# A decoder layer with its self-attention products in parts of the array, fp32 keys and values, and every engine's order rewritten

## The edit

The self-attention's scores are made from plain fp32 arrays, by matmuls that use 32 of the 128 rows of the array, four of them on different rows and into four banks; its values by matmuls that write 32 of the 128 columns, four side by side into one bank. The masks are written to the banks ahead of the scores. Of the 8 transposed tiles 4 are copied by ScalarE, where VectorE copied all 8. Keys and values of the cross-attention are made in plain fp32, straight from the loaded weights, of which all four pairs have buffers of their own; the high and low parts of those weights and of the context are gone. The queries are multiplied by their norm before they are transposed, by VectorE, in place of a plain copy by ScalarE; the bias of the softmax is then the maximum itself. Of Wo, chunks 2 and 3 of the last group are used in plain fp32, all others in high and low parts. Wq and Wo have two raw buffers each, as before. The loop over the groups is written out on every engine, in a new order, with which engine splits which chunk; so are the loads.

```diff
-MADE = ((0, 0), (0, 1), (1, 0), (1, 1), (0, 2), (1, 2), (0, 3), (1, 3))
+MADE = ((0, 0), (0, 1), (0, 2), (0, 3), (1, 0), (1, 1), (1, 2), (1, 3))
+BUFFERS = {"wq": 2, "wo": 2}
+PLAIN = {"wq": ((),) * XKVH, "wo": ((), (), (), (), (), (), (), (2, 3))}
...
-        raw_wkv = [sb(f"raw_wkv{i}", [P, 2, C, 2 * XD]) for i in range(2)]
-        wkv = [split(f"wkv{i}", [P, 2, C, 2 * XD]) for i in range(2)]
+        wkv = [sb(f"wkv{i}", [P, 2, C, 2 * XD]) for i in range(PAIRS)]
...
-            def scores(n):
...
-                split_matmuls(pe, bank[:], [(a_qT[0][:, g, :], a_qT[1][:, g, :], *keys)], stop=False)
-                pe.matmul(bank[:], ident16[:], mask[:].rearrange("p t s -> p (t s)"), start=False, stop=True).then_inc(as_ps, 1)
+            def scores(b, g):
+                pe.wait_ge(aqT_ok, b + 1)
+                pe.wait_ge(akb_ok, 1)
+                for r in range(4):
+                    rows = slice(32 * r, 32 * (r + 1))
+                    mm = pe.matmul(a_ps_s[r][:, 2 * g * S:2 * (g + 1) * S], a_qT[rows, 2 * b + g, :],
+                                   a_kb[rows].rearrange("p i s -> p (i s)"), start=False, stop=g == 1)
+                    if g == 1:
+                        mm.then_inc(as_ps, 1)
...
-            def values(n):
...
-                for h in range(4):
-                    head = 4 * half + h
-                    mm = pe.matmul(ps_o[:, g * S:(g + 1) * S], a_v[:, head * P:(head + 1) * P], a_pT[n % 2][:, h, :],
-                                   start=n == 0 and h == 0, stop=n == TILES - 1 and h == 3)
+            def values(b):
...
+                for i in range(2):
+                    for r in range(4):
+                        mm = pe.matmul(ps_o[32 * r:32 * (r + 1), 2 * b * S:2 * (b + 1) * S], a_v[:, 2 * r + i, :],
+                                       a_pT[b][:, r].rearrange("p (g i) s -> p g i s", i=2)[:, :, i, :], start=i == 0, stop=i == 1)
                 mm.then_inc(apv_ps, 1)
...
-                    mm = split_matmuls(pe, kv_bank(n)[:].rearrange("p (h w) -> p h w", h=2),
-                                       [(hi[:, c, :], lo[:, c, :], wkv[i % 2][0][:, :, c, :], wkv[i % 2][1][:, :, c, :])],
-                                       start=c == 0, stop=c == C - 1)
+                mm = pe.matmul(kv_bank(n)[:].rearrange("p (h w) -> p h w", h=2), rows[:, c, :], wkv[i][:, :, c, :],
+                               start=c == 0, stop=c == C - 1)
...
-                dve.tensor_tensor(bias[:, two], neg_max[:, two], q_rms[:, j % 2, two], ALU.mult).then_inc(bias_ok, 1)
...
+            def queries_scaled(j):
+                dve.wait_ge(q_rms_ok, j + 1)
+                wait(dve, qT_ps, j)
+                dve.tensor_tensor(q_raw[:].rearrange("p (g d) -> p g d", g=XG), ps_q[:].rearrange("p (g d) -> p g d", g=XG),
+                                  q_rms[:].unsqueeze(2).broadcast_to([P, XG, XD]), ALU.mult).then_inc(q_ok, 1)
...
+            load_x()
+            load_self_keys_values()
+            load_tables()
+            load_self_queries(0)
+            load_self_queries(1)
+            load_weights("wq", 0)
+            load_keys_values(0)
+            load_context()
+            load_self_output()
+            load_keys_values(1)
+            load_weights("wq", 1)
+            load_keys_values(2)
+            load_keys_values(3)
+            load_weights("wo", 0)
+            load_weights("wo", 2)
+            load_weights("wq", 2)
+            load_weights("wo", 1)
...
+            masked(2)
+            masked(3)
+            scores(0, 0)
+            scores(0, 1)
+            self_queries_transposed(1)
+            keys_values(0, 0)
+            masked(4)
+            keys_values(0, 1)
+            keys_values(0, 2)
+            keys_values(0, 3)
+            masked(5)
+            probs_transposed(0)
...
+            values(0)
+            probs_transposed(4)
+            keys_values(1, 0)
...
+            cross_values(5, (0, 1, 2, 3))
+            project_output(4, 2)
+            project_output(4, 3)
+            cross_probs_transposed(6, 0)
+            queries_transposed(7)
+            cross_probs_transposed(6, 1)
+            project_output(5, 0)
```

More of the change, by code:

```diff
@@ L58, in plain_matmuls @@
     return mm
[L61 to L70, removed]
 def decoder_layer(nc, io):
@@ L98, in decoder_layer @@
+        raw = {k: [sb(f"raw_{k}{i}", [P, 4, D]) for i in range(BUFFERS[k])] for k in ("wq", "wo")}
+        parts = {k: [split(f"{k}{i}", [P, SLOTS[k], D]) for i in range(2)] for k in ("wq", "wo")}
         a_wq, a_wo = raw["wq"][1], raw["wo"][1]
[L100 to L103, removed]
@@ L204, in made, with is_split, splits, groups @@
             return MADE.index((rows, pair)) + 1
+        def is_split(kind, j, c):
+            return c not in PLAIN[kind][j]
+        def splits(kind, j, c):
+            return sum(is_split(kind, i, c) for i in range(j + 1))
+        def groups(some, j):
+            return sum(bool(some(i)) for i in range(j + 1))
+        def split_heads(j):
+            return [g for g in range(XG) if is_split("wo", j, g)]
+        def full_heads(j):
+            return [g for g in range(XG) if not is_split("wo", j, g)]
@@ L249, in load_keys_values, with load_x, load_self_keys_values @@
[L249 to L256, removed]
+            def load_x():
+                sp.dma_start(x[:], io["x"]).then_inc(x_in, 16)
+            def load_self_keys_values():
+                sp.dma_start(a_wkv, io["a_wkv"]).then_inc(a_wkv_in, 16)
@@ new lines, in _ @@
+            query_rms(4)
+            low("wo", 2, 0)
+            low("wo", 2, 1)
+            low("wo", 3, 3)
+            dequantised(0)
+            query_rms(5)
+            low("wq", 6, 1)
+            key_rms(7)
+            low("wo", 4, 3)
+            low("wq", 7, 1)
+            query_rms(6)
+            dequantised(1)
+            low("wo", 4, 1)
+            low("wo", 5, 0)
+            query_rms(7)
+            low("wo", 6, 0)
+            low("wo", 6, 3)
+            low("wo", 6, 1)
@@ L401, in _ @@
+            chunks_added(1)
+            low("wo", 7, 1)
+            low("wo", 7, 0)
+            chunks_added(2)
+            chunks_added(3)
+            base_made()
             row_rstd(2)
@@ L502, in _, with high @@
-            act.wait_ge(apv_ps, TILES)
-            for half in range(2):
+                some = split_heads(j)
+                act.wait_ge(o_ps, j + 1)
+                wait(act, y_ps, 2 * j)
+                act.activation(oT[0][:, 0:len(some), :].rearrange("p g s -> p (g s)"), ps_o[:, 0:len(some) * S],
+                               ACT.Copy).then_inc(o_hi, 1)
+            def high(kind, j, c):
+                weights_high(act, lambda out, src: act.activation(out, src, ACT.Copy), kind, j, c)
@@ new lines, in _ @@
+            queries_squared(6)
+            keys_high(7)
+            high("wo", 4, 0)
+            probs(5, 0)
+            probs(5, 1)
+            queries_high(6)
+            high("wo", 4, 1)
+            output_high(4)
+            probs_high(5, 0)
+            probs_high(5, 1)
+            high("wo", 5, 0)
+            queries_squared(7)
+            high("wo", 5, 3)
+            probs(6, 0)
+            probs(6, 1)
+            output_high(5)
+            probs_high(6, 0)
+            probs_high(6, 1)
@@ new lines, in output_full, with low @@
+            def output_full(j):
+                some = full_heads(j)
+                dve.wait_ge(o_ps, j + (2 if j == LAST else 1))
+                if j < LAST and split_heads(j):
+                    dve.wait_ge(o_hi, groups(split_heads, j))
+                wait(dve, y_ps, 2 * j)
+                source = ps_q[:, 0:2 * S] if j == LAST else ps_o[:, some[0] * S:]
+                dve.tensor_copy(oT_full[:, some[0]:, :].rearrange("p g s -> p (g s)"), source).then_inc(o_full, 1)
+            def low(kind, j, c):
+                weights_low(dve, kind, j, c)
@@ L810, in _ @@
                                          ALU.subtract).then_inc(out_ok, 1)
+            row_moments(0)
+            normalised(0)
+            rows_copied()
+            self_keys_rotated()
+            queries_rotated(0)
+            parities()
+            keys_blocked()
+            key_scales()
+            queries_rotated(1)
+            self_values_placed()
+            maxima(0)
+            high("wq", 0, 0)
+            maxima(1)
+            low("wq", 0, 3)
+            inverse_totals(0)
@@ new lines, in _ @@
+            maxima(2)
+            maxima(3)
+            inverse_totals(1)
+            inverse_totals(2)
+            inverse_totals(3)
+            values_low(0)
+            self_probs_copied(0)
+            low("wq", 0, 2)
+            self_probs_copied(2)
+            keys_scaled(0)
+            maxima(4)
+            maxima(5)
+            maxima(6)
+            high("wq", 1, 2)
+            inverse_totals(4)
+            maxima(7)
+            inverse_totals(5)
+            keys_low(0)
@@ new lines, in _ @@
+            inverse_totals(6)
```

(189 more changed lines are left out.)

1242 lines of the change are left out of this document (692 added, 550 removed).

## The program it belongs to

```python
# x, ctx: (8, 128, 512) fp32
x = x + self_attention(layernorm(x))            # 32 heads of 16, 8 key/value heads, rotary, causal softmax, @ Wo.T
x = x + cross_attention(layernorm(x), ctx)      # below
x = x + layernorm(x) @ dequantised_4bit(W).T + bias

def cross_attention(lat, ctx):                  # 32 query heads, 8 key/value heads, head size 128
    kv = concatenate([ctx, lat], axis=1)        # 256 rows
    q = rms_norm((lat @ Wq) per head) * wq_norm # Wq: 512 x 4096
    k = rms_norm((kv @ Wk) per head) * wk_norm  # Wk: 512 x 1024
    v = kv @ Wv                                 # Wv: 512 x 1024
    probs = softmax(q @ k.T / sqrt(128))
    return (probs @ v) @ Wo                     # Wo: 4096 x 512
```

## Where the time went without the edit

| | before |
|---|---|
| time, median of 3 runs | 178.54 us (178.19 to 178.56) |
| span of the profiled execution, slowest core (core 1) | 177.9 us |
| spans of the 8 cores | 173.3 to 177.9 us |
| TensorE matmuls busy | 153.2 us (86%) |
| VectorE busy | 134.9 us (76%) |
| ScalarE busy | 107.8 us (61%) |
| GpSimd busy | 114.2 us (64%) |
| TensorE / VectorE busy, 40 to 70 us | 26.27 / 18.28 us |
| TensorE / VectorE busy, 70 to 130 us | 56.85 / 56.41 us |
| TensorE / VectorE busy, 130 to 160 us | 22.91 / 27.71 us |
| TensorE / VectorE busy, 160 to 178 us | 14.36 / 7.42 us |
| ScalarE busy, 20 to 30 us | 10.00 us |
| bytes read from HBM | 25.46 MB |

### Its profile

One profiled execution on the slowest core, in us unless ns is written; L12 is line 12 of the kernel. 1 busy time (PEld: TensorE's weight loads), 2 busy tenths in 40 slices (PEclk: granted clock), 3 DMA queues, 4 the chain that ended last, 5 costly groups with the idle time before them and its releaser, 6 DMA issues.

```text
span 177.9 us, 2653 instructions; the slowest of 8 cores (173.3 to 177.9 us)
## 1 busy us (share of the span) xinstructions
PE 153.2 (86%) x765; PEld 120.7 (68%) x765; DVE 134.9 (76%) x253; ACT 107.8 (61%) x357; POOL 114.2 (64%) x116
## 2 busy tenths in 40 slices
PE   6794999789989975949999999999983996959984
PEld 6563668675766854738887886887863785828762
DVE  0448696861558478998998998998999999694344
ACT  2005599912377589597499499499228965662200
POOL 1817488860547789866319909909973999998040
PEclk9998799999999999988999999999998799996999
DMA  6898940067994920680299156067060008100001
GB/s 126 203 317 265 352 162 2 2 236 204 265 309 179 368 94 0 199 274 4 29 299 329 55 192 282 0 184 287 4 236 0 0 0 255 42 2 4 0 0 59
DMA packets 5822, 25.89 MB, mean 146 GB/s; under 512 B 1072, under 2 KB 2352, under 8 KB 3120
## 3 DMA queue, kind: packets, MB, share of 16 engines
q1 hardware_dynamic: 5808, 25.73, 44.7%
HBM read 25.46 MB, written 0.26 MB: 145 GB/s over the span
## 4 chain that ended last, share of the span: by engine, by line
DVE 25%; PE 18%; issue 15%; ACT 15%; POOL 13%; DMA 12%; ACTq 0%; DVEq 0%; POOLq 0%; SPq 0%
DMA raw_wq<-in_x_wq 10%; PE ps_y L51 7%; DVE neg_max L653 4%; ACT p L457 4%; ACT wq_hi L481 4%; DVE wq_lo L217 4%; DVE p L664 3%; POOL p L357 3%; DVE qT_lo L647 2%; ACT q_squares L443 2%; POOL wkv_lo L232 2%; DVE pT_lo L669 2%; PE ps_p L917 2%; POOL raw_wo L357 2%; PE ps_s L51 2%
## 5 line engine op out<-in xcount | busy, mean ns | idle before, releaser
L217 POOL TENSOR_TENSOR wo_lo<-raw_wo,wo_hi 128x512 fp32r<-128x512 f32 x32 | 48.6, 1539 | 2.6 <-DVE wo_hi L210 2.6
L457 ACT ACTIVATE p<-ps_s,bias,q_rms 128x256 f32<-128x256 f32 x32 | 17.8, 564 | 18.7 <-DVE bias L657 18.7
L217 DVE TENSOR_TENSOR wq_lo<-raw_wq,wq_hi 128x512 fp32r<-128x512 f32 x26 | 20.8, 825 | 2.0 <-ACT wq_hi L481 1.5
L481 ACT ACTIVATE wq_hi<-raw_wq 128x512 fp32r<-128x512 f32 x32 | 20.0, 661 | 2.6 <-DMA raw_wq<-in_x_wq 2.6
L917 PE MATMUL ps_p<-ident,p 128*128 128x128 f32 x60 | 10.2, 297 | 12.5 <-DVE p L664 10.4
L917 PEld LDWEIGHTS ps_p<-ident,p 128*128 128x128 f32 x60 | 6.9, 146 | 16.4 <-DVE p L664 14.3
L305 POOL TENSOR_TENSOR k_rms<-k_mean,rms_eps 128x2 f32<-128x2 f32 x8 | 3.3, 417 | 22.8 <-ACT k_squares L422 22.8
L664 DVE TENSOR_TENSOR p<-p,inv 128x512 f32<-128x512 f32 x16 | 15.9, 991 | 0.6
L51 PE MATMUL ps_y<-wo_hi,oT_hi 128*128 128x512 f32 x32 | 15.5, 485 | 0.2 <-DVE oT_lo L675 0.2
L51 PE MATMUL ps_y<-wo_lo,oT_hi 128*128 128x512 f32 x32 | 14.1, 439 | 0.0
L51 PE MATMUL ps_y<-wo_hi,oT_lo 128*128 128x512 f32 x32 | 14.0, 438 | 0.0
(11 more groups left out here) (253 smaller groups left out, 474.0 us busy)
## 6 DMA issues: line engine op xcount, KB each, us to landing
raw_wq<-in_x_wq SPq DMA_DIRECT2D x8, 1024.0 KB, 8.3
raw_wo<-in_x_wo SPq DMA_DIRECT2D x8, 1024.0 KB, 6.1
raw_wkv<-in_x_wkv SPq DMA_DIRECT2D x4, 1024.0 KB, 8.9
raw_wq<-in_a_wq SPq DMA_DIRECT2D x2, 512.0 KB, 8.8
raw_wo<-in_a_wo SPq DMA_DIRECT2D x1, 1024.0 KB, 15.3
raw_wo<-in_a_wkv SPq DMA_DIRECT2D x1, 512.0 KB, 6.0
raw_wkv<-in_q SPq DMA_DIRECT2D x1, 512.0 KB, 7.6
raw_wkv<-in_q_scale SPq DMA_DIRECT2D x1, 512.0 KB, 8.7
```

The lines of the kernel that those rows point to most:

```text
L217: eng.tensor_tensor(parts[kind][j % 2][1][:, c, :], raw[kind][j % 2][:, c, :], f32(parts[kind][j % 2][0][:, c, :]), ALU.subtract).then_inc ...
L457: e = act.activation(p[:, g, :], ps_s[h][:, g % 2 * KV:(g % 2 + 1) * KV], ACT.Exp, bias=bias[:, g:g + 1], scale=q_rms[:, j % 2, g:g + 1], ...
L481: weights_high(act, lambda out, src: act.activation(out, src, ACT.Copy), kind, j, c)
```

## Timing with the edit

Run time went down by 6.9%.

The changed kernel takes 166.62 us, median of 4 runs (165.07 to 167.59), against 178.5 us (178.19 to 178.56) before: a ratio of 0.931, 95% interval 0.925 to 0.937. The profiled execution is the 165.07 us one; its slowest core, core 7, has a span of 163.3 us, against 177.9 us on core 1 before.

The account below looks back on a forecast made before the run. ScalarE's self-attention softmax was taken to set the pace up to about 40 us, then TensorE and VectorE alternately. From 178.5 us, 3.5 for an earlier self-attention end and 7.5 for less idle time gave 167.5 us, range 160.5 to 175.

Parts of the forecast that it names:

- The self-attention ends 3 to 4 us earlier: Self-attention stage: array-sharing small matmuls and Wq 1 loads no longer waiting for its end were to save 3.5 us.
- TensorE's total falls by about 3 us: TensorE, whole kernel: plain keys and values add 7 us, cheaper self-attention scores and values give back more; net about 3 us less.
- behind the self-attention it has about the same work: TensorE behind the self-attention: 117 us of work in 135 us before, about the same work after the change.
- Of 18 us idle the new order takes 7 to 9: TensorE behind the self-attention: moving VectorE's work into 40 to 70 us and behind 150 us removes 7 to 9 us idle.
- VectorE's total falls by only some 4 us: VectorE, whole kernel: loses 10.6 us low parts and 8.9 us bias, gains query scaling and about 17 weight pieces.
- VectorE loses 8.9 us of bias: VectorE's softmax bias product: its removal was counted as 8.9 us less VectorE work.
- The waits of 10.47 and 7.09 us for Wq should go: Chain's two waits for Wq: should vanish because loads of Wq 1 no longer wait for the self-attention's end.
- The rival: Written-out lists put a late-load or late-partner instruction ahead of the chain; plain products' 7 us stay: 181 us, slower chance 0.08.

## Review

### Why the prediction was right, and in which steps it was not

**The main cause.** In the loop over the 8 groups TensorE no longer waits for VectorE: from the first group's scores to the complete sum it waited 13.2 us for it before (10.4 of them for the scaled probabilities) and 0.4 us after. Its clock gained too: before it was granted 0.96 in the loop and 0.89 in the last group, after it 1.00 in both. The relief of VectorE, ScalarE and GpSimd is needed for that: with the splitting of the keys' and values' weights and the bias product put back into the changed kernel, their results read by nothing, it took 181.8 us, with TensorE idle for 10.2 us of the loop again and VectorE busy for 97% of it. And the largest part of the relief brings little by itself: with plain fp32 keys and values as the only change to the old kernel, undisturbed cores took 171.7 us (median), some 4 us less than before, where the whole change brings them to 162.3. The other 9 us or so come with the rest of the change: the bias product gone (put back alone it cost some 3 us), the written-out order and shares, the keys and values moved ahead of the loop, the scaled queries. How much each of these is worth, the runs do not part. With the old lists on all engines and all the new arithmetic the kernel took 201.3 us, but there TensorE also waited 13.6 us in the loop for scaled queries that this order makes too late.

**The total** was forecast at 167.5 us and came out at 166.6. Its terms were not all right, and that they add up so closely is in part luck: one of 3.5 us had the wrong sign, and two gains behind it were larger than forecast.

**"The self-attention ends 3 to 4 us earlier"** failed in its sign. It ended 4.3 us later, at 47.4 us. It was to be shortened by matmuls that share the array. They do share it: eight scores take 1.08 us instead of 3.56, eight value products 1.00 instead of 3.53. But nothing waited for them, although TensorE had been busy before for 9.97 of the 10 us (20 to 30) in which ScalarE was busy throughout. With the sharing undone the kernel took 165.8 us, no more than with it. TensorE waited 2.42 us for the context's rows and 2.16 us for probabilities, and made keys and values at a granted clock of 0.70 on average from 20 to 30 us; with the array unshared, it held 1.00 over the same stage. The stage does hold 9 of the 32 chunks of keys and values that were not in it before, some 8 us of TensorE's work at 0.92 us each, and that is how it pays.

**"TensorE's total falls by about 3 us"** and **"behind the self-attention it has about the same work"** (117 us) were mis-sized. The total fell by 6.2 us, from 153.2 to 147.0, and behind the self-attention TensorE was busy for 117.3 us before and 108.9 after (20.60 + 71.78 + 11.40 + 5.07), 8.4 less. As instructions the work is nearly what was forecast: 23 plain chunks at 0.90 us for 32 split ones at 0.70 are 1.7 us less. What the forecast put at nothing is the clock. Before, TensorE was at the lower of its two levels for parts of 70 to 90, 130 to 140 and 160 to 170 us (0.92, 0.83 and 0.83 of the full clock), in or right behind stretches in which it had waited; by the granted clocks that is, as an estimate, up to 5.8 us of busy time, and after the change the clock behind the self-attention is 1.00. The matmuls with a low part of Wo show it: 439 ns each on average before, 395 after. So TensorE's waits for VectorE seem to have cost more than their own length; that they lowered the clock is read from where the stretches lie, and no run tried it. A wait need not do so: with plain keys and values alone in the old kernel TensorE waited 7.3 us for the probabilities on core 6, at a mean clock of 1.00.

**"Of 18 us idle the new order takes 7 to 9"** had the right mechanism and was a little small: 17.5 us idle became 7.1, 10.4 less. So the stretch behind the self-attention fell by 18.9 us, from 134.8 to 115.9: 8.4 less work and 10.4 less idle time. With the 4.3 us lost ahead of it that is the 14.6 us between the two profiled spans. The medians lie 11.9 us apart; the profiled execution was the fastest of the four.

**"VectorE's total falls by only some 4 us"** was mis-sized: it fell by 20.1, from 134.9 to 114.8. Counted were the parts removed and added at the old mean times. Not counted was that VectorE's instructions get shorter when fewer of GpSimd's long ones run beside them, and GpSimd was relieved by 36.3 us (114.2 to 77.9) where the forecast had over 15: the 16 multiplications of the probabilities fell from 991 to 734 ns on average, 4.2 us, a low part of Wq from 825 to 714. Nor were VectorE's parts in the self-attention, such as the low parts of its keys and queries and half of the copies of its probabilities, some 5.5 us. That GpSimd lengthens them is shown by moving 15 low parts from VectorE to GpSimd: the multiplications rose to 934 ns, TensorE waited 7.2 us for them again, and undisturbed cores took some 8 us longer, although VectorE had 15 instructions less to do; a part of the 8 us may be GpSimd's norms, which then also came later. The Trainium skill has the rule in "SBUF — State Buffer", section "Who interferes with whom": two SBUF inputs on VectorE and a reading GpSimd instruction contend for a port pair that one of them locks. By that rule the trace agrees, to 0.02 us, for GpSimd instructions over 512 or 1,024 elements a row; its powers over 4 elements a row held VectorE up in none of 32 cases.

**"VectorE loses 8.9 us of bias"** counted 16 products at 556 ns, and put back alone they were 9.0 us of VectorE's time again (560 ns each), but only some 3 us of the kernel's. Most of the 9.0 us is waiting: a product takes 0.16 us free and up to 1.6 us behind a GpSimd instruction, and the exponentials wait with it.

**"The waits of 10.47 and 7.09 us for Wq should go"** held for Wq and not for loads as such. The chain that ended last after the change crosses two other loads:

```profile
5.99 13.79 DMA ctxT<-in_ctxT
...
52.41 13.46 DMA raw_wo<-in_x_wo
```

The context's rows are the eighth load to be issued, behind Wq 0 and the first keys' weights; the second part of Wo is issued at 52 us, because a load ahead of it in the list waits for parts of Wo 0. TensorE itself waited little for them, 2.4 us for the context.

**The rival**, that a late load or partner ahead of the chain gives 181 us, did not come about. A small disturbance comes near it all the same: the same kernel with the bias product put back is at 169 to 171 us where every core kept the clock, with 15 low parts moved to the other engine at 175.5 us or more.

### What to carry to other kernels

When TensorE waits for VectorE in a dense loop, take work off VectorE even at a price on TensorE, and look for slots ahead of the loop into which TensorE's extra work fits; but lay the lists of all engines out anew for the new load: by the spans of undisturbed cores, plain keys and values in the old order brought some 4 us of 13. Look at the granted clock where TensorE waits; a wait may be followed by some microseconds at the lower level. Before you move an instruction with two SBUF inputs from VectorE to GpSimd, look at what both do at that time: the move can cost more than the work it takes away. Matmuls made cheaper in a stage that waits for softmax and loads bought nothing here, and may even have cost clock.

### What the runs showed of the hardware that was not expected

A VectorE instruction over 2 elements a row, both inputs in SBUF, took 0.16 us, or until the end of the GpSimd instruction under way, up to 1.62 us, if that one worked on 512 or 1,024 elements a row; it ended within 0.03 us of it in 55 of 55 cases on 8 cores. Inside a GpSimd power over 4 elements a row, 1.01 to 1.33 us long, it took 0.16 us in 32 of 32. Sixteen such instructions on the path cost some 3 us.

With less work on TensorE its clock was lower. With shared matmuls the clock granted from 15 to 45 us was 0.83 on the slowest core and 0.83 to 0.94 on all eight; with the unshared ones, 3.3 to 3.5 times as long, it was 1.00 on the slowest and 0.94 to 1.00 on all. The chip is not the reason: the changed kernel with splits and bias product put back, which shares the array and ran on the same chip as the unshared one, had 0.83 on core 7. The fuller stage ended 0.8 us later (the product with Wo began at 44.77 against 43.95 us), which the kernel's time does not show. Whether the longer matmuls keep the clock up by themselves, or by filling the 2.42 us in which TensorE waited for the context's rows, no run parts.
